# Three fp32 chunks instead of four in the down matmul of a mixture-of-experts layer

### What is the reference?

```python
fs = _grouped_routing_scores(router_scores)        # weights, zero where an expert isn't chosen
up = jnp.einsum('td,edh->teh', xt, Wup) + bup
gate = jnp.einsum('td,edh->teh', xt, Wgate) + bgate
h = jax.nn.silu(up) * gate * fs[:, :, None]
out = jnp.einsum('teh,ehd->td', h, Wdown) + fs @ bdown
```

### Which lines change?

One chunk per pair moves from the fp32 path to the split path, and the chunks that stay whole are 4, 9 and 15 instead of 3, 7, 11 and 15. The tiles of split weights grow by one chunk, that of fp32 weights shrinks by one, the small tiles lent from sort_b begin one chunk further on, and the load of the split chunks' weights comes in three pieces (of 4, 4 and 5 chunks) instead of four of 3.

```diff
-    WHOLE = [3, 7, 11, 15]
+    WHOLE = [4, 9, 15]
     SPLIT = [k for k in range(CH) if k not in WHOLE]
...
         def lent(first, width, rows=P):
-            return sort_b[0:rows, 3 * PT + first:3 * PT + first + width]
+            return sort_b[0:rows, len(SPLIT) * P + first:len(SPLIT) * P + first + width]
...
-            for n, k in enumerate(WHOLE):
-                sp_eng.dma_start(sort_b[:, 3 * n * P:3 * (n + 1) * P], Wdown[:, (k - 3) * P:k * P]).then_inc(w_in, 16)
+            for first, k in zip([0] + [k + 1 for k in WHOLE], WHOLE):
+                n = SPLIT.index(first)
+                sp_eng.dma_start(sort_b[:, n * P:(n + k - first) * P], Wdown[:, first * P:k * P]).then_inc(w_in, 16)
```

### What did one profiled run look like?

One profiled execution on the slowest core, in us unless ns is written; L12 is line 12 of the kernel. 1 busy time (PEld: TensorE's weight loads), 2 busy tenths in 40 slices (PEclk: granted clock), 3 DMA queues, 4 the chain that ended last, 5 costly groups with the idle time before them and its releaser, 6 DMA issues.

```text
span 879.2 us, 15347 instructions
## 1 busy us (share of the span) xinstructions
PE 757.7 (86%) x3409; PEld 369.6 (42%) x3409; DVE 794.1 (90%) x1440; ACT 591.5 (67%) x1110; POOL 645.0 (73%) x579
## 2 busy tenths in 40 slices
PE   5888888589999999999999930056999999999998
PEld 3355555434444444444444410012444544444543
DVE  6999999789999999999999997998988888888864
ACT  3678787589999999999999930002545545545543
POOL 4455556569999999999999940000988888888886
PEclk9999999689999999999999975578999999999999
DMA  7410000025454545454555538400789889789830
GB/s 228 140 51 0 0 0 0 1 97 211 196 209 197 206 200 206 200 205 201 204 202 202 203 132 281 184 1 1 241 282 301 266 283 308 264 278 304 263 134 25
DMA packets 61666, 151.79 MB, mean 173 GB/s; under 512 B 6406, under 2 KB 27974, under 8 KB 61126
## 3 DMA queue, kind: packets, MB, share of 16 engines
q1 hardware_dynamic: 52646, 146.78, 46.5%
q10 hardware_dynamic: 8992, 4.71, 1.8%
HBM read 76.23 MB, written 71.30 MB: 168 GB/s over the span
## 4 chain that ended last, share of the span: by engine, by line
DVE 57%; PE 32%; issue 5%; ACT 3%; DMA 1%; DVEq 1%; POOL 0%; POOLq 0%; ACTq 0%; SPq 0%
DVE sort_a L686 19%; DVE high_banks L686 19%; PE low_banks L1399 6%; PE high_banks L1371 6%; PE high_banks L1376 5%; PE high_banks L1378 5%; PE high_banks L1377 5%; DVE sort_c L605 2%; DVE stat L588 1%; DVE state L626 1%; ACT exl L1092 1%; DMA sort_c<-sort_b 1%; PE low_banks L1237 1%; DVE rstd L657 1%; PE high_banks L1367 1%
## 5 line engine op out<-in xcount | busy, mean ns | idle before, releaser
L498 POOL TENSOR_TENSOR h_ring<-h_ring,s_scan 128x512 f32<-128x512 f32 x256 | 325.1, 1275 | 12.2 <-ACT h_ring L1123 5.6
L296 POOL TENSOR_TENSOR sort_b<-sort_a,sort_b 128x512 f16<-128x512 f32 x192 | 228.3, 1217 | 129.1 <-ACT sort_b L1155 127.0
L1155 ACT ACTIVATE sort_b<-sort_a 128x512 f16<-128x512 f32 x192 | 113.9, 624 | 130.9 <-DVE sort_a L981 119.9
L1117 ACT ACTIVATE s_scan<-low_banks,par 128x512 f32<-128x512 f32 x256 | 175.8, 687 | 1.0
L1123 ACT ACTIVATE h_ring<-low_banks,par 128x512 f32<-128x512 f32 x256 | 175.8, 687 | 0.8
L686 DVE TENSOR_TENSOR sort_a<-high_banks,sort_a 128x512 f32<-128x512 f32 (+21 forms) x181 | 169.7, 984 | 1.2
L686 DVE TENSOR_TENSOR high_banks<-high_banks,sort_a 128x768 f32<-128x768 f32 (+21 forms) x183 | 165.8, 934 | 1.7
L1399 PE MATMUL low_banks<-sort_c,sel 128*128 (+1 forms) x256 | 97.2, 382 | 5.7 <-DVE sort_c L931 3.3
L1291 PE MATMUL low_banks<-h_hi,up_hi 128*128 (+1 forms) x256 | 97.5, 381 | 0.7 <-ACT scores L1098 0.7
L1292 PE MATMUL low_banks<-h_lo,up_hi 128*128 (+1 forms) x256 | 97.5, 381 | 0.0
L1293 PE MATMUL low_banks<-h_hi,up_lo 128*128 (+1 forms) x256 | 97.5, 381 | 0.0
(11 more groups left out here) (248 smaller groups left out, 1265.1 us busy)
## 6 DMA issues: line engine op xcount, KB each, us to landing
gated_up<-h_ring SPq DMA_DIRECT2D x128, 512.0 KB, 2.6
h_ring<-gated_up SPq DMA_DIRECT2D x32, 512.0 KB, 4.4
h_hi<-gated_up SPq DMA_DIRECT2D x32, 512.0 KB, 4.5
h_lo<-gated_up SPq DMA_DIRECT2D x32, 512.0 KB, 4.9
xres<-in_x SPq DMA_DIRECT2D x32, 128.0 KB, 2.3
up_hi<-gated_up SPq DMA_DIRECT2D x8, 512.0 KB, 4.3
up_lo<-gated_up SPq DMA_DIRECT2D x8, 512.0 KB, 5.1
gate_hi<-gated_up SPq DMA_DIRECT2D x8, 512.0 KB, 5.3
```

Source lines behind the costliest of these rows:

```text
L296: ops.tensor_tensor(act_lo[:, k % RING, :], act[:, k % RING, :], act_hi[:, k % RING, :], ALU.subtract).then_inc(done, 1)
L498: nc.gpsimd.tensor_tensor(h, h, silu_up[:, k % 4, :], ALU.mult).then_inc(gated_up, 1)
L1117: A(silu_up[:, k % 4, :], bank[k % 2][:], ACT.Silu, bias=bup_c[:, k:k + 1], scale=1.0 / W_SCALE).then_inc(silu_done, 1)
```

### How long did it take before?

| | |
|---|---|
| median of 3 runs | 879.86 us (879.72 to 883.38) |
| profiled execution, own time | 881.02 us |
| its span | 879.2 us |
| TensorE matmul busy in the span | 757.7 us (86%) |
| VectorE busy | 794.1 us (90%) |
| GpSimd busy | 645.0 us (73%) |
| ScalarE busy | 591.5 us (67%) |

### What did the forecast say?

TensorE was taken to bound the last stage: 879.86 us less 3.4 us over sixteen pairs gives 876.5 us at best; with a third of the gain lost to waits, 877.6 us, 8 times in 10 between 875.9 and 885.0.

### Did it help?

The edit cost 1.2% of the run time.

The changed kernel takes 891.48 us, the median of three runs (889.74 to 894.40), against 879.86 us: a ratio of 1.0124, 95% interval 1.0086 to 1.0162. It is slower by 1.2%, outside the range that was forecast. The profiled executions took 889.74 us (span 887.9) and 881.02 us (span 879.2).

A forecast was written before the change was run, and what follows sets the result against it.

The forecast's parts named there:

- TensorE bounds the last stage: Last stage: TensorE busy 16.15 of 16.15 us and 16.00 of 16.00 us, so its time per pair sets the stage's length.
- a chunk moved to the split path saves TensorE 0.21 us per pair: Last stage: an fp32 chunk holds TensorE 0.86 us, a split one about 0.65 us; 0.21 us less per pair.
- sixteen times over: Last stage: the saving per pair recurs in all sixteen pairs, 3.4 us in total, all on the path.
- thirteen remainders cost GpSimd 15.3 us a pair and fit under TensorE's 15.8 us: Last stage: remainders at 1.18 us each; GpSimd's idle time per pair must shrink from 1.78 us to about 0.5.
- a third of the gain would go to TensorE's waits: Last stage: a third of the 3.4 us gain lost to waits, as remainders come in longer runs.
- a lag of 1.5 us in a run of five: Last stage: TensorE eats a split chunk and selection in 0.87 us against GpSimd's 1.18, leaving GpSimd 1.5 us further behind.
- The strongest way to the slower side: Last stage: GpSimd keeps 1.78 us idle, a pair takes 17.1 us, kernel near 896 us; slower by over 0.5%: 0.20.

### Why was the prediction wrong: remainders and products held up, not one remainder too many?

The forecast was 877.6 us, 0.3% less than before; the kernel takes 891.48 us, 1.2% more.

**That TensorE bounds the last stage: right for the kernel before.** It was busy for the whole of 32.21 us per two pairs. After the change it was not: 32.89 of 33.54 us.

**That a chunk moved to the split path saves TensorE 0.21 us per pair: right, and hidden.** The saving shows where nothing else makes TensorE wait. With VectorE's choices of experts replaced by reductions of one SBUF input (so the choice is left out for the later pairs), two pairs take 32.11 us in the kernel before and 31.69 us in the changed kernel with its fp32 chunks at 5, 10 and 15: 0.42 us less, as forecast, and TensorE is full in both. That this holds sixteen times over was too much: the first pair, from its bias matmuls to those of the second, took 0.90 us longer (19.33 against 18.43 us), and of the 3.4 us the whole kernel gained 1.2 us (878.83 against 880.05 us).

**That thirteen remainders cost GpSimd 15.3 us a pair and fit under TensorE's 15.8 us: this step failed.** It took one price per remainder, 1.18 us, out of the kernel before, where four remainders of twenty-four were held up, by 1.42 us per two pairs. Busy time was 16.0 us per pair after the change, and with 0.76 us of idle time a pair took 16.77 us. The extra is collisions: VectorE's tensor_tensor, scan, tensor_scalar and scalar_tensor_tensor on SBUF tensors and GpSimd's remainders held each other up, six remainders of twenty-six taking 1.34 to 2.08 us instead of 1.16. Replacing the choices by one-input reductions alone took the changed kernel from a ratio of 1.0124 to 1.0019; in the kernel before the same edit gave 0.9984. In the last pairs, where VectorE has no choices to make, thirteen remainders did fit: a pair took 15.85 us there, with TensorE full and GpSimd busy for 15.11 and 14.60 us.

**That a third of the gain would go to TensorE's waits: wrong by more than ten times.** A third of the forecast 0.42 us is 0.14 us per two pairs; the waits took 33.54 - 31.69 = 1.85 us. Worked out from the starts of its matmuls, TensorE lost about 1.1 us of this ahead of split chunks, which wait for a remainder, about 0.5 us ahead of selections, which wait for VectorE's product, and the rest in small pieces. The forecast counted GpSimd's total and a lag of 1.5 us in a run of five. It left out VectorE, whose choosing operations grew from 5.30 to 7.64 us per two pairs, and it left out that a late remainder feeds back. TensorE works in order, so while it waits for a remainder, the selection of the chunk six places ahead waits behind it, then VectorE's product, ScalarE's copy, and GpSimd itself: after the change GpSimd was idle at one place only, 0.94 and 0.58 us ahead of chunk 10, just where its run of five begins. The way in which each wait leads to the next is read from the trace; that order counts was tested. With four fp32 chunks and twelve remainders as before, but the fp32 chunks at 4, 9, 14 and 15, the kernel took 887.62 us, a ratio of 1.0077. With thirteen remainders and the fp32 chunks at 5, 10 and 15 it took 883.56 us, a ratio of 1.0029.

**The main cause**, then: with the fp32 chunks at 4, 9 and 15, GpSimd's remainders collide with the operations by which VectorE chooses the experts of later pairs, and come later than TensorE needs them; TensorE waits for remainders and for VectorE's products, 1.85 us per two pairs. Taken off this are the 0.52 us by which 31.69 us lies under the 32.21 us before the change (0.42 us of the moved chunk, 0.10 us of the replaced choices); eight times the 1.33 us that remain is 10.6 us. The thirteenth remainder is not the cause by itself: leaving it out alone still gave a ratio of 1.0052, and keeping it with another order and the choices replaced gave 0.9971. Of the kernels measured that make thirteen remainders and all choices of experts, none beat the kernel before; the nearest was the one with the fp32 chunks at 5, 10 and 15, at 1.0029.

The strongest way to the slower side that the forecast gave had the right place, TensorE waiting for GpSimd, and the wrong make-up: it kept 1.78 us of idle time per pair and the price of 1.18 us, for 17.1 us a pair; measured were 0.76 us of idle time and a price of 1.23 us (32.03 / 26).

The Trainium skill, "SBUF — State Buffer", section "Who interferes with whom", says that a VectorE instruction with two SBUF inputs contends with a GpSimd instruction that reads SBUF, under a lock held for the whole instruction. The trace agrees: the tensor_tensor issued 1.10 us before a remainder's end finished 0.55 us after it, and the next remainder took 1.60 us. By the same section of the Trainium skill an instruction with at most one SBUF input outside the two-port modes does not contend; here the product with one input in PSUM and the reductions lengthened no remainder. The fp32 tensor_scalar, with one SBUF tensor as input, did lengthen one, to 1.34 us; in which mode it ran no run shows.

What stays open: how order and collisions share the loss, since the order also decides which operations collide. Two pairs took 33.54 us with the fp32 chunks at 4, 9 and 15 and 32.66 us at 5, 10 and 15; with the choices replaced they took 32.30 and 31.69 us. So the order is worth 0.88 or 0.61 us and replacing the choices 1.24 or 0.97 us, by whether the other has been done. What stays in the first order when the choices are replaced is mostly TensorE's wait for remainders (0.55 us); what stays in the second with the choices as they are is mostly its wait for VectorE's products (0.8 us). The order alone is not enough for a loss, as the last pairs show. By the shortest times that the choosing operations took in any run, the reductions are also about 0.6 us lighter per two pairs; what that part alone is worth was not tested.

### What carries over to other kernels?

A busy time per operation taken from an engine with slack is a price with its collisions partly hidden: before filling the slack, list the operations of VectorE with two SBUF tensors and look at the longest, not the median, of GpSimd's, and at how much VectorE's own grow. Where one engine is full and works in order, and the engine that feeds it is nearly full (GpSimd was busy for 28.50 of 32.21 us here), the order of unequal pieces can be worth as much as their number: here one constant, 4, 9 and 15 or 5, 10 and 15, moved the time by 0.9%, while the moved chunk was worth 0.4% by the forecast. A change that moves work and order at once needs a run that changes the order alone.

### What did the runs show of the hardware?

GpSimd's remainder of 128x512 fp32 to fp16 takes 1.16 us, and 1.12 us from start to start in a row, with TensorE and ScalarE at work beside it. Met by a VectorE operation with two SBUF tensors it takes 1.60 us, met by a scan of 512 columns 2.08 us, met by an fp32 tensor_scalar of 512 columns 1.34 us. VectorE's own operation grows with it: the tensor_tensor took 1.65 us after the change, of which 0.55 us lay behind the remainder that held it up, against 0.68 us before the change, where no remainder ran beside it. The scan took 2.10 us, against 1.28 us in the routing stage, where GpSimd was idle.
